# Second layer's output stage and mixture of experts as one stage: shared experts between its tiles, five PSUM banks in a ring

## The diff under test

One function, `phase_tail`, takes the place of both; there is no border between the output stage and the mixture of experts. Tiles 0 to 15 instead of 0 to 11 have their shared experts ahead of the routed ones, in groups of 2, 4, 4, 4 and 2 (`SHF`); tiles 16 to 24 follow behind, in groups of 4, 4 and 1 (`SHS`).

The work is cut into pieces: an up pair (cost 2 a tile) and a down sum (cost 4). A planner at build time gives each loop step the pieces for which the tiles are ready and for which 2.25 cost units a step have been saved up (`RATE`). By it the up pairs 0 to 3 (two tiles each) stand in steps 8, 10, 12 and 14, the up pairs 4 to 8 (four tiles each) in steps 16, 23, 27, 31 and 34, the down sums of tiles 0 and 1 in steps 19 and 21: 64 cost units of 192. PE does a step's pieces ahead of that step's transposes; ScalarE and VectorE follow two and three steps later. The other 128 units stand behind the loop, with the routing's products between them at fixed costs (`beside`, `after`).

The loop has 37 steps: groups are (2, 4, 5, 5, 4, 3, 2), so the first tile is normalized in step 5 instead of 7, and statistics come a step later. The product of h and its sigmoid is done by GpSimd. x has four load buffers instead of six, and the transposes, the scores and the turned scores one bank each instead of two. The one-hots of the chosen experts are made in the loop, set by set. Shared products go round five banks in order of issue, each waiting for the reader of the product five earlier. In the routing the overflow base is packed into the place (`BASE`), which drops a product and a reduction for each of the two choices. Tiles 16 to 24 at the end have their x loaded at once into the expert weights' memory and their down sum added there, so that a combine is two operations for every tile.

```diff
-GRP = (5, 5, 5, 5, 3, 2)
+GRP = (2, 4, 5, 5, 4, 3, 2)
 GSET = (8, 8, 6, 3)
+SHF = (2, 4, 4, 4, 2)
+SHS = (4, 4, 1)
+RATE = 2.25
+BASE = 8192
...
+    for n in range(LAST):
+        while k < len(units):
+            kind, i = units[k]
+            need = step_of[groups[i // KT][-1]] + 2 if kind == "up" else 0
+            if n < need or spent + cost(kind, i) / 2 > RATE * max(0, n - step_of[groups[0][-1]] - 1):
+                break
+            spent += cost(kind, i)
+            k += 1
+        upto.append(k)
...
+            for n in range(NT + 1):
+                if n < NT:
+                    q_.wait_ge(sgd, n + 1)
+                    nc.gpsimd.tensor_tensor(sg[:, n % HB, :], sg[:, n % HB, :], h[:, n % HB, :], ALU.mult).then_inc(gated, 1)
+                m = n - 1
+                if m >= 0:
+                    q_.wait_ge(gated, m + 1)
+                    q_.wait_ge(xl[m % XS], 16 * (m // XS) + 16)
+                    nc.gpsimd.tensor_tensor(acc[:, m, :], sg[:, m % HB, :], xt[:, m % XS, :], ALU.add).then_inc(xd, 1)
...
+            def bank_free(x):
+                if bank_before[x] is not None:
+                    kind, i = bank_before[x]
+                    t.wait_ge({"gate": sch, "value": shd, "down": zd}[kind], i + 1)
+                return ring[bank_of[x]]
...
+            for n in range(LAST):
+                for kind, i in units[by(n - 1):by(n)]:
+                    if kind == "up":
...
+                        shared_gate(i)
+                        shared_value(i)
+                    else:
+                        shared_down(i)
+                for i in gates.get(n, ()):
+                    t.wait_ge(nd, i + 1)
+                    wait(t, cn, i)
...
+            for kind, i in parts[1]:
+                if kind == "up":
+                    shared_mul(i)
+                else:
+                    shared_add(i)
+                for _ in range(2 if kind == "up" else 1):
+                    if combined < NSH or kind == "down" and combined < i:
+                        combine(combined)
+                        combined += 1
+            while combined < NT:
+                combine(combined)
+                combined += 1
```

More of the change, by code:

```diff
@@ L1890, with phase_tail @@
 assert sum(GSET) == NT
-def phase_sage(nc, K, a, acc, own, xmid, tab3, s13, top, tix):
-    XB = 6
+SHF = (2, 4, 4, 4, 2)
+SHS = (4, 4, 1)
+assert sum(SHF) + sum(SHS) == NT
+NSH = sum(SHF)
+HR = 6
+NW = 4
+FT = F1 // P
+RATE = 2.25
+BASE = 8192
+assert N * TOP < BASE and CAP1 % P == 0
+def phase_tail(nc, K, a, acc_ctx, acc, own, xmid, tab3, xsh, ys, s13, s2, top, tix, out):
+    XS = 4
     HB = 3
     NB = 3
+    PB = 10
+    CH = NT * TOP // PB
+    XB = 4
+    RING5 = 5
+    SR = 6
+    SM = max(SHF + SHS)
     starts = [sum(GRP[:j]) for j in range(len(GRP))]
@@ L1915, in phase_sage @@
             tops_at.setdefault(done_at[j] + 2 + i // 3, []).append((j, first[j] + i))
+        marks_at[done_at[j] + 2 + (k - 1) // 3] = j
     LAST = max(tops_at) + 1
-    with Phase(nc, "sg") as p:
-        gw = s13[0:E1, 0, 0, :]
[L1919 to L1932, removed]
+    bounds = [sum((SHF + SHS)[:j]) for j in range(len(SHF + SHS) + 1)]
@@ new lines, in phase_tail @@
+    groups = [list(range(bounds[j], bounds[j + 1])) for j in range(len(SHF + SHS))]
+    G1 = len(SHF)
+    parts = []
+    for part in (range(G1), range(G1, len(groups))):
+        seq = []
+        for j in part:
+            for f in range(KT):
+                seq.append(("up", j * KT + f))
+                if f == 0 and j != part[0]:
+                    seq += [("down", n) for n in groups[j - 1]]
+        parts.append(seq + [("down", n) for n in groups[part[-1]]])
+    cost = lambda kind, i: 2 * len(groups[i // KT]) if kind == "up" else KT
@@ L1956, in phase_sage @@
         found = p.sem("found")
[L1957 to L2062, removed]
@@ L2195, in phase_moe @@
+        freed = p.sem("freed")
+        xq = [p.sem(f"xq{q}") for q in range(XB)]
         ab = p.sem("ab")
+        vb = p.sem("vb")
         ssd = p.sem("ssd")
@@ new lines, in shared_down @@
+            def shared_down(n):
+                j = [n in tiles for tiles in groups].index(True)
+                i = n - groups[j][0]
+                t.wait_ge(shd, (j + 1) * KT)
+                o = bank_free(("down", n))
+                for f in range(KT):
+                    ins = tens.matmul(o[:], shT[:, (j * KT + f) % HR, i * P:(i + 1) * P], s2[:, f, :],
+                                      start=(f == 0), stop=(f == KT - 1))
+                ins.then_inc(syd, 1)
+            for kt in range(KT):
+                ins = tens.transpose(psG[:, kt * E1:(kt + 1) * E1], gw[:, kt * P:(kt + 1) * P], K.ident[0:E1, 0:E1])
@@ new lines, in _, with scores_of @@
+            ins.then_inc(gt, 1)
+            def scores_of(j):
+                t.wait_ge(cn, first[j] + GSET[j])
+                t.wait_ge(gc, 1)
+                wait(t, scd, j)
+                for kt in range(KT):
+                    for r, tiles in enumerate(lanes[j]):
+                        ins = tens.matmul(psG[r * E1:(r + 1) * E1, 0:len(tiles) * P], gT[:, kt, :],
+                                          own[:, tiles[0]:tiles[-1] + 1, kt * P:(kt + 1) * P],
+                                          start=(kt == 0), stop=(kt == KT - 1))
+                ins.then_inc(gp, 1)
@@ L2448, in _ @@
+            for kind, c in units[by(LAST - 3):]:
+                if kind == "up":
+                    shared_act(c)
             c_.wait_ge(routed, 1)
```

701 lines of the change are left out of this document (400 added, 301 removed).

## What the kernel has to compute

```python
h = mean @ W_l + b + x_norm @ W_r              # sums over neighbours are there before the stage
x = x + h * sigmoid(h)                         # output stage of the second graph layer
xn = layernorm(x)
scores = sigmoid(xn @ gate_w.T)                # 64 experts
top_scores, top_idx = top_k(scores, 2)
gates = 2.5 * top_scores / top_scores.sum(-1)
routed = sum over k of gates[k] * expert[top_idx[k]](xn)    # silu(xn w1) * (xn w3) @ w2
shared = silu(xn @ sw1) * (xn @ sw3) @ sw2     # dense, 512 -> 512 -> 512, every node
out = x + shared + routed
```

## The kernel as it stood

| | us |
|---|---|
| median of 3 runs | 2437.38 |
| profiled execution | 2435.4 |
| its span | 2433.6 |
| PE busy in it | 2013.9 (83%) |
| VectorE busy | 1410.6 (58%) |
| ScalarE busy | 1027.4 (42%) |
| GpSimd busy | 1058.0 (43%) |

### Profiler output for the unedited kernel

One profiled execution on the slowest core, in us unless ns is written; L12 is line 12 of the kernel. 1 busy time (PEld: TensorE's weight loads), 2 busy tenths in 40 slices (PEclk: granted clock), 3 DMA queues, 4 the chain that ended last, 5 costly groups with the idle time before them and its releaser, 6 DMA issues. The chain is left out here.

```text
span 2433.6 us, 35397 instructions
## 1 busy us (share of the span) xinstructions
PE 2013.9 (83%) x8616; PEld 1271.2 (52%) x8616; DVE 1410.6 (58%) x2982; ACT 1027.4 (42%) x3218; POOL 1058.0 (43%) x1076
## 2 busy tenths in 40 slices
PE   6847888888886527698999999934899999999998
PEld 4736666666664314343333333312345888888534
DVE  6647888988888651346656665674663222222343
ACT  2326777777775503335556555645101111111100
POOL 1047777777772205106777777742001111111331
PEclk9978999999998658898999999966899999999999
DMA  5658888888874686516777777784224999999652
GB/s 145 127 172 240 237 240 243 244 246 242 236 227 148 221 290 117 160 70 209 211 211 211 211 211 211 211 262 148 93 69 152 359 367 369 364 369 359 233 199 90
DMA packets 272612, 530.73 MB, mean 218 GB/s; under 512 B 43107, under 2 KB 121547, under 8 KB 272259
## 3 DMA queue, kind: packets, MB, share of 16 engines
q0 software_dynamic: 80544, 261.97, 37.1%
q1 hardware_dynamic: 177043, 240.65, 29.0%
q10 hardware_dynamic: 14864, 26.29, 3.3%
HBM read 443.01 MB, written 86.57 MB: 218 GB/s over the span
## 5 line engine op out<-in xcount | busy, mean ns | idle before, releaser
L852 POOL DMA_INDIRECT g_G<-tab,src_of_item x440 | 445.4, 1012 | 175.4 <-issue 107.2
L917 PE MATMUL g_psA<-g_G,g_oh 128*128 128x261 f32 x1760 | 443.0, 398 | 61.0 <-DVE g_G L1067 48.4
L1156 POOL DMA_INDIRECT g_G<-tab,src_of_tile x392 | 370.8, 946 | 233.3 <-POOLq L129 113.3
L974 ACT ACTIVATE g_G<-g_G 128x64 f32<-128x64 f32 x1760 | 425.1, 336 | 0.0
L1201 PE MATMUL g_psA<-g_G,g_oh 128*128 x832 | 388.6, 611 | 29.1 <-SPq L1165 20.9
L1233 DVE TENSOR_TENSOR acc<-acc,g_psA 128x512 f32 x416 | 285.7, 687 | 185.1 <-PE g_psA L1201 144.4
L917 PEld LDWEIGHTS g_psA<-g_G,g_oh 128*128 128x128 f32 x1760 | 326.9, 194 | 122.8 <-DVE g_G L1067 59.3
L1201 PEld LDWEIGHTS g_psA<-g_G,g_oh 128*128 128x128 f32 x832 | 147.1, 190 | 266.5 <-issue 265.0
L2418 PE MATMUL mo_bank<-mo_xT,mo_w 128*128 128x128 f32 x2304 | 269.1, 275 | 0.2 <-ACT mo_xT L2455 0.2
L2323 POOL DMA_INDIRECT mo_g<-tab,mo_slot x72 | 68.0, 945 | 455.4 <-PE mo_bank L2408 326.8
L2418 PEld LDWEIGHTS mo_bank<-mo_xT,mo_w 128*128 128x128 f32 x2304 | 263.0, 192 | 1.0 <-ACT mo_xT L2455 0.5
(11 more groups left out here) (424 smaller groups left out, 2546.9 us busy)
## 6 DMA issues: line engine op xcount, KB each, us to landing
mo_w<-in_L_ffn_w SPq DMA_DIRECT2D x216, 512.0 KB, 8.2
ys<-mo_y ACTq DMA_DIRECT2D x72, 256.0 KB, 5.5
g_ot<-reld SPq DMA_DIRECT2D x27, 512.0 KB, 6.0
ys<-r_zeros SPq DMA_DIRECT2D x24, 512.0 KB, 10.6
g_G<-tab,src_of_item POOLq DMA_INDIRECT x440
g_pen<-pend SPq DMA_DIRECT2D x216, 32.0 KB
tab<-fi_row SPq DMA_DIRECT2D x25, 261.0 KB, 2.8
xmid<-at_x SPq DMA_DIRECT2D x25, 256.0 KB, 5.6
```

Source lines behind the costliest of these rows:

```text
L852: q.indirect_dma_start(G[:, j % RING, :], None, tab0, bass.IndirectOffsetOnAxis(K.src[:, j:j + 1], 0)).then_inc(gs[g % 3], 16)
L917: ins = tens.matmul(psA[u][:, f, 0:HW], oh[:, n % OR, h, :], G[:, r + h, f * HW:(f + 1) * HW], start=(h == 0), stop=(h == SUP - 1))
L974: ins = sc.activation(x, x, ACT.Copy, scale=G[:, r, hd * HC + HD:(hd + 1) * HC])
L1156: g.indirect_dma_start(G[:, (j + 1) % MR, :], None, table, bass.IndirectOffsetOnAxis(K.src1[:, j:j + 1], 0)).then_inc(got[j % MR], 16)
```

## A guess before measuring

The prediction took the chain of waits along PE from routing to the end as the bound, with PE 41% busy in the loop. Front +18 and end -48 gave -30 from 2437.4: 2407 us, range 2383 to 2434.

## Timing with the edit

The kernel now needs 1.5% less time.

The changed kernel takes 2398.27 us (median of four runs, 2396.3 to 2402.51) where the kernel before takes 2437.15 on the same chip: a ratio of 0.9847, 95% interval 0.9829 to 0.9864. That is 39 us faster; 30 were forecast. The profiled execution took 2402.51, the longest of the four, with a span of 2400.7: 32.9 under the span of before.

A forecast was written before the change was run, and what follows sets the result against it.

The forecast's parts named there:

- First transposes: Start of PE's transposes in the tile loop: at 1619 us, against 1621.28 before.
- The pace of the first steps: Loop steps 0 to 24: 3.15 us a step, GpSimd's two operations (2.53) plus 0.6, against 2.5 before.
- Steps 16 to 32: Loop steps with four-tile ups, downs and gates: from 1654 to 1746 us, a gate step 7.2.
- The end of the loop: Last up, half a gate and its sigmoids, and the last routing operations: from 1746 to 1759 us.
- The two corrections: On the loop's summed end: 8 us off for ScalarE catching up, 6 added for records at 1.2 GHz after rests.
- Loop's end: End of the tile loop: 1757 us against 1719.3 before, 38 longer; bounds 1731 and 1790.
- Behind the loop: Routing stretch: 128 units 109.8 us, PE's routing products about 10, waits 4: 124 us, to 1881, 18 later than before.
- The end: After the routed experts: 108 units, five bare combines and the finish, 108.1 us, 48 less; bounds 40 and 53.
- moved but not covered: Rival: every unit in the loop lengthens it, GpSimd adds 16 us; loop's end 1790, total 2440; chance 0.16.
- Only GpSimd lengthens the loop: Faster rival: the rings have more slack, only GpSimd's steps lengthen the loop; its end 1731, total 2381; chance 0.17.
- PE stays at 1.2 GHz: Slower rival: PE keeps the low clock in the loop, +46 us, total 2453; chance 0.10.
- The signs: First expert product 10 to 28 us later, PE's last record about 36 earlier, GpSimd over 75% busy, ScalarE idle 5.

The follow-up runs named there:

- d1: The changed kernel with added products that nobody reads, placed where PE rests in the loop: 2404.7 us, ratio 0.9854 to the kernel before.
- a4: The changed kernel with three of the five combines behind the last sum moved ahead of it: 2393.1 us, ratio 0.9820 to the kernel before.
- a1: The changed kernel with all 192 units behind the loop and none in it: 2432.1 us, ratio 0.9981 to the kernel before.
- c4: The changed kernel with no unit in the loop and the product h*sigmoid back on VectorE: 2427.8 us, ratio 0.9966 to the kernel before.
- a2: The changed kernel with the product h*sigmoid back on VectorE, GpSimd keeping the add alone: 2395.9 us, ratio 0.9825 to the kernel before.
- a3: The changed kernel with twelve tiles ahead of the experts and thirteen behind: 2413.2 us, ratio 0.9904 to the kernel before.

## Looking back

### Why the prediction was right, and where it was off

The direction and the mechanism held: the loop covers more than half of the units moved into it, routing shrinks (22.0 us: 13.7 are the 16 units fewer, 6.0 PE's waits), and the end loses the moved tiles. The size was 9 us short against the medians and 3 against the profiled pair. That it is only 3 is in part luck: the front came 6 us earlier than forecast and the end took 3 longer. The other 6 are the two profiled executions: that of before lies 1.7 under its median, that of after 4.2 above. The traces do not place these 6 us: the stage starts anywhere from 1597 to 1607 us in the thirteen traces of changed kernels, and the same loop took 149.2 and 151.9.

- **First transposes**: 1619 forecast, 1618.5 measured.
- **The pace of the first steps, a mis-sized term**: 3.15 forecast, 2.93 measured. I had added 0.6 for the sum's turn; the add is stretched by 0.47, and GpSimd's next operation begins before the last is through. Step 16 was due at 1654 and came at 1649.5: eleven steps at 0.22 less are 2.4 of it and the first transposes 0.5; the rest is that PE begins the up right behind the transposes of step 15 (1648.61) and not a whole step after them. Rule and trace still agree in kind: by the Trainium skill ("SBUF — State Buffer", Who interferes with whom) the two block each other, and the add is longer by most of the 0.60 of the sum that is left when it begins. The size does not agree: 2.53 plus the sum's time, as the prediction has it by that rule, would be 3.28 with the 0.75 here, and 2.93 was measured.
- **Steps 16 to 32**: 92 us forecast (1654 to 1746), 91 measured (1649.5 to 1740.4, the last transposes' end), gate step 6.8 for 7.2. The end of the loop took 13.0 for 13.
- **The two corrections**: of -8 for slack and +6 for cold records the second was too small. Six stretches of eight records, each shortly after a rest of PE, took longer than such a stretch takes at the higher level, by 10 us in all: the gate halves of ups 4 to 7 (5.58, 5.97, 4.23, 4.99) and the down sum of step 19 (5.76) against 3.60, and the gate half of up 0 (3.58) against 1.89. (The expectation of d1 counts the 5.76 among the pairs.) Step times agree with the uncorrected sum, so the slack paid for about as much; how much, no run shows. Loop's end: 1757 forecast, 1753.4 measured.
- **Behind the loop**: 124 forecast, 121.4 measured; VectorE 79 and 77.4. PE's waits went from 6.6 to 0.6 where I took 4 off.
- **The end, a term left out**: 108.1 forecast, 111.3 measured. The PE part is 93.6 for 92.7. That GpSimd's 50 gathers "still end before PE does" failed: it was worked out for their number alone, not for the buffer that tile 20's combine holds, and the last two were issued after PE's last product. The wait is 2.62 us, and a4 removes it together with three of the bare combines.
- **The rivals**: "moved but not covered" falls by a1 (25.9 of 55). "Only GpSimd lengthens the loop" falls by the same run and by c4: GpSimd's part is about 4 us, not the 16 (25 steps of 0.65) that it was priced at. "PE stays at 1.2 GHz": the granted clock was 0.81, and 10 us is what the cold records of the units come to.
- **The signs**: the first expert product came 12.2 later (1877.7; 10 to 28 forecast), PE's last record 41 earlier where about 36 was forecast. Two signs came out otherwise. GpSimd over 75% busy holds up to its last add (1695.1), not for the loop, where it is 47%. And at step 31 ScalarE waits not for a copy but 10.10 us for the gate behind the unit; at 16, 23 and 27 the waits are 6.75, 5.58 and 7.19, longer than the 5 forecast.

### What to carry to other kernels

When one engine's work is moved into another stage's gaps, price it by that engine's idle time in each stage and not by engine shares of the whole: here 64 units of 55 us cost the loop 26 us and the next 40, of 34 us, only 10 to 13; after that routing's own chain was the floor, which made room for one more tile there. Look too at the work that was in the stage before: the transposes and gate products among the units became 13.6 us shorter, because PE's clock was higher. At the end of a program, count the operations that only begin after the last product, and look at which buffer each last gather waits for.

### What was not expected of the hardware

The same instructions take different times in the loop from one execution to the next, because PE's clock rises at other places: the first half of up 5 took 5.97 us in the changed kernel, at a granted clock of 0.59, and 3.60 in a4, at 1.00, and up to there the two programs do not differ. When VectorE's sum and GpSimd's operation meet, the later one pays: GpSimd's add grew from 1.26 to 1.73 in the change, VectorE's sum from 0.75 to 0.98 in a2. The pair in the earlier trace rows where both grew fits this, as another sum of 0.74 us had begun at 1604.26, 0.23 before the add. And in a3 PE's first use of a gathered tile came 6.9 us after PE was free for it, where one issue takes GpSimd about 0.95 us (0.94 in the earlier trace rows): a gather at the end of a chain costs more than its issue.
